# Attention: products with V and with ones bunched two steps at a time, three step buffers of P, O and sums copied out of PSUM by ScalarE

### What is the reference?

```python
att = jnp.einsum('bhqd,bhkd->bhqk', q, k) / math.sqrt(HEAD_DIM)
causal = jnp.triu(jnp.ones((s, s), dtype=bool), k=1)
att = jnp.where(causal[None, None, :, :], jnp.float32(-1000000000.0), att)
att = jax.nn.softmax(att, axis=-1)
out = jnp.einsum('bhqk,bhkd->bhqd', att, v)
```

### Which lines change?

P gets three step buffers in place of two. The products with V and with ones run after the last job of every second step, for the two steps before: first V for both steps, then ones for both. ScalarE copies the sums and then O from PSUM to SBUF (raw), and VectorE normalises from there; the next half's products wait for those copies and no longer for the normalised O. The first turn of rows of a group stands after 22 tiles (ROW_AT) where it stood after 16. For the first group 32 tiles are made ahead of the jobs and the other 16 with jobs 0 to 15; its second turn of rows comes at job 15, and the tiles of the second group begin there. The buffer of shift rows is single, and waits that counted buffers (NO) are renumbered.

```diff
-    NS, NA, NO = 3, 3, 1
+    NS, NA, NP = 3, 3, 3
     STEPS = [(half, k) for half in range(NCH) for k in range(TT * (half + 1))]
     JOBS = len(STEPS) * HG
     TILES = [(h, t, 0) for h in range(HG) for t in range(TT)]
     TILES += [(h, t, part) for h in range(HG) for t in range(TT, NQT) for part in range(2)]
     N_LOW = HG * TT
-    TURN_AT = 2
-    FROM, TO, NORM_AT = 3, 46, 4
+    HEAD, OWN = 32, 16
+    FROM, TO = 3, 46
     NQ, QUADS = 3, NHG * B
-    ROW_JOBS = (N_LOW, len(TILES) + 1)
+    ROW_AT = 22
+    ROW_JOBS = (ROW_AT, len(TILES) + 1)
     RING = len(TILES) + len(ROW_JOBS)
     K_ROWS = 3 * HD
     K_ALL = K_ROWS + 2
...
         top1 = s.sb("top1", [P, HG, TT, 2])
         topm = s.sb("topm", [P, HG, TT])
         shift = s.sb("shift", [P, NCH, TT, HG, 2])
-        shift_rows = s.sb("shift_rows", [2 * HG, NQ, NCH, CH])
-        p = s.sb("p", [P, 2, HG, CH])
+        shift_rows = s.sb("shift_rows", [2 * HG, NCH, CH])
+        p = s.sb("p", [P, NP, HG, CH])
         sums = s.sb("sums", [P, CH])
         inv = s.sb("inv", [P, CH // HD])
         rec = s.sb("rec", [P, CH])
         oT = s.sb("oT", [P, B, L])
+        raw = s.sb("raw", [P, 2, CH])
         zeros = s.sb("zeros", [P, Z_ROWS // P, D])
         ps_s = s.ps("ps_s", [P, NS, CH])
         ps_a = s.ps("ps_a", [P, NA, CH])
-        ps_o = s.ps("ps_o", [P, NO, CH])
-        ps_l = s.ps("ps_l", [P, NO, CH])
+        ps_o = s.ps("ps_o", [P, CH])
+        ps_l = s.ps("ps_l", [P, CH])
 
         consts, small_ok, rows_of_ones_ok, cast_ok, z_ok, w_in = (s.sem(n) for n in (
             "consts", "small_ok", "rows_of_ones_ok", "cast_ok", "z_ok", "w_in"))
         s_full, exp_ok, a_full, top_ok, topm_ok, first_ok, shift_ok, r_full, rows_ok = (s.sem(n) for n in (
             "s_full", "exp_ok", "a_full", "top_ok", "topm_ok", "first_ok", "shift_ok", "r_full", "rows_ok"))
-        pv_ok, turned_ok, inv_ok, rec_ok, norm_ok = (s.sem(n) for n in ("pv_ok", "turned_ok", "inv_ok", "rec_ok", "norm_ok"))
+        pv_ok, raw_ok, turned_ok, inv_ok, rec_ok, norm_ok = (s.sem(n) for n in (
+            "pv_ok", "raw_ok", "turned_ok", "inv_ok", "rec_ok", "norm_ok"))
         z_out = s.pool_dma_sem("z_out")
         qk_in = [s.sems(f"qk_in{n}_", HG) for n in range(NQ)]
         v_in, o_out = s.sems("v_in", NQ), s.sems("o_out", B)
...
         width = [CH - span(k // HG)[0] for k in range(JOBS)]
-        upto = lambda k: len(TILES) * sum(width[FROM:k + 1]) // sum(width[FROM:TO])
-
-        def tiles_ahead(k):
-
-            return range(upto(k - 1), upto(k)) if FROM <= k < TO else range(0)
+
+        def upto(k, first):
+            return len(TILES) * sum(width[first:k + 1]) // sum(width[first:TO]) if k >= first else 0
+
+        def tiles_ahead(g, k):
+
+            if g + 1 == QUADS or k >= TO:
+                return range(0)
+            if g:
+                return range(upto(k - 1, FROM), upto(k, FROM))
+            lead = 6 if k >= OWN - 1 else 0
+            return range(max(upto(k - 1, OWN), lead * (k >= OWN)), max(upto(k, OWN), lead))
+
+        def tiles_own(g, k):
+
+            return range(HEAD + k, HEAD + k + 1) if g == 0 and k < OWN else range(0)
+
+        def turns_own(g, k):
+
+            return k == (2 if g else OWN - 1)
 
         def ring(j):
 
-            return j + (j >= N_LOW)
+            return j + (j >= ROW_AT)
 
         def bank(g, r):
...
                 if r in ROW_JOBS:
                     pe.wait_ge(rows_ok, Z + g * NCH + ROW_JOBS.index(r) + 1)
                 else:
-                    pe.wait_ge(top_ok, Z + g * len(TILES) + r - (r > N_LOW) + 1)
+                    pe.wait_ge(top_ok, Z + g * len(TILES) + r - (r > ROW_AT) + 1)
 
             def tile(g, j):
                 h, t, part = TILES[j]
...
                 half, kb = STEPS[step]
                 lo, hi = span(step)
                 if kb == 0:
-                    pe.wait_ge(norm_ok, Z + g * NCH + half + 1)
+                    pe.wait_ge(raw_ok, Z + (g * NCH + half) * 2)
                 if step == 0:
                     pe.wait_ge(v_in[b], Z + loads * 16)
                 pe.wait_ge(exp_ok, Z + NS + g * JOBS + (step + 1) * HG)
                 for h in range(HG):
                     r = slice(h * HD, (h + 1) * HD)
-                    dst = (ps_l if sums else ps_o)[r, half % NO, lo:hi]
-                    last = nc.tensor.matmul(dst, ones[:, :] if sums else v_rows[:, b, kb, r], p[:, step % 2, h, lo:hi],
+                    dst = (ps_l if sums else ps_o)[r, lo:hi]
+                    last = nc.tensor.matmul(dst, ones[:, :] if sums else v_rows[:, b, kb, r], p[:, step % NP, h, lo:hi],
                                             start=(kb == 0), stop=(kb == (half + 1) * TT - 1))
                 last.then_inc(pv_ok, 1)
 
             pe.wait_ge(consts, Z + 32)
-            for j in range(len(TILES)):
-                if j == N_LOW:
+            for j in range(HEAD):
+                if j == ROW_AT:
                     turn_rows(0, 0)
                 tile(0, j)
             pe.wait_ge(cast_ok, Z + 2)
...
                     if k % (TT * HG) == 0 and k // (TT * HG) < NCH:
                         pe.wait_ge(shift_in[n_buf][k // (TT * HG)], Z + loads * HG * 16)
                     score(g, k)
-                    if k == TURN_AT:
+                    for j in tiles_own(g, k):
+                        tile(g, j)
+                    if turns_own(g, k):
                         turn_rows(g, 1)
-                    if g + 1 < QUADS:
-                        for j in tiles_ahead(k):
-                            if j == N_LOW:
-                                turn_rows(g + 1, 0)
-                            tile(g + 1, j)
-                    if h % 2 and step:
-                        weigh(g, step - 1, h == 3)
-                    elif h % 2 and g:
-                        weigh(g - 1, len(STEPS) - 1, h == 3)
+                    for j in tiles_ahead(g, k):
+                        if j == ROW_AT:
+                            turn_rows(g + 1, 0)
+                        tile(g + 1, j)
+                    if h == HG - 1 and step % 2 == 0 and (step or g):
+                        done, end = (g, step) if step else (g - 1, len(STEPS))
+                        for sums in (False, True):
+                            for last in (end - 2, end - 1):
+                                weigh(done, last, sums)
             for sums in (False, True):
-                weigh(QUADS - 1, len(STEPS) - 1, sums)
+                for last in (len(STEPS) - 2, len(STEPS) - 1):
+                    weigh(QUADS - 1, last, sums)
 
         @block.scalar
         def _(act):
...
             nc.scalar.copy(mask_b[:, :], mask[:, CH - P:CH]).then_inc(cast_ok, 1)
 
             def read_rows(g, half):
-                b, loads = slot(g)
                 act.wait_ge(r_full, Z + NCH + g * NCH + half + 1)
-                act.wait_ge(shift_in[b][half], Z + (loads - 1) * HG * 16)
-                nc.scalar.copy(shift_rows[:, b, half, :], ps_a[0:2 * HG, bank(g, ROW_JOBS[half]), :]).then_inc(rows_ok, 1)
+                if g:
+                    n_buf, loads = slot(g - 1)
+                    act.wait_ge(shift_in[n_buf][half], Z + loads * HG * 16)
+                nc.scalar.copy(shift_rows[:, half, :], ps_a[0:2 * HG, bank(g, ROW_JOBS[half]), :]).then_inc(rows_ok, 1)
+
+            def read_out(g, half):
+                act.wait_ge(pv_ok, Z + (g * len(STEPS) + (len(STEPS) if half else TT)) * 2)
+                act.wait_ge(norm_ok, Z + g * NCH + half)
+                nc.scalar.copy(raw[:, 1, :], ps_l[:, :]).then_inc(raw_ok, 1)
+                nc.scalar.copy(raw[:, 0, :], ps_o[:, :]).then_inc(raw_ok, 1)
 
             read_rows(0, 0)
             for g in range(QUADS):
...
                     lo, hi = span(step)
                     act.wait_ge(s_full, Z + g * JOBS + k + 1)
 
-                    if h == 0 and (step or g):
-                        act.wait_ge(pv_ok, Z + (g * len(STEPS) + step - 1) * 2)
-                    nc.scalar.activation(p[:, step % 2, h, lo:hi], ps_s[:, k % NS, lo:hi], ACT.Exp, scale=SCALE).then_inc(exp_ok, 1)
-                    if k == TURN_AT:
+                    if h == 0 and (step >= NP or g):
+                        act.wait_ge(pv_ok, Z + ((g * len(STEPS) + step - NP) // 2 * 2 + 2) * 2)
+                    nc.scalar.activation(p[:, step % NP, h, lo:hi], ps_s[:, k % NS, lo:hi], ACT.Exp, scale=SCALE).then_inc(exp_ok, 1)
+                    if turns_own(g, k):
                         read_rows(g, 1)
-                    if g + 1 < QUADS and N_LOW in tiles_ahead(k):
+                    if ROW_AT in tiles_ahead(g, k):
                         read_rows(g + 1, 0)
+                    if k == HG - 1 and g:
+                        read_out(g - 1, 1)
+                    if k == (TT + 1) * HG - 1:
+                        read_out(g, 0)
+            read_out(QUADS - 1, 1)
 
         @block.vector
         def _(dve):
-            nc.vector.nop().then_inc(norm_ok, NO)
```

(40 more changed lines are left out.)

### Where does the old version spend its time?

One profiled execution on the slowest core, in us unless ns is written; L12 is line 12 of the kernel. 1 busy time (PEld: TensorE's weight loads), 2 busy tenths in 40 slices (PEclk: granted clock), 3 DMA queues, 4 the chain that ended last, 5 costly groups with the idle time before them and its releaser, 6 DMA issues. The chain is left out here.

```text
span 3108.8 us, 31679 instructions
## 1 busy us (share of the span) xinstructions
PE 2315.9 (74%) x9729; PEld 1344.4 (43%) x9729; DVE 1850.7 (60%) x2341; ACT 990.1 (32%) x1419; POOL 974.2 (31%) x550
## 2 busy tenths in 40 slices
PE   7999657666666666666299598799997799159992
PEld 3444222222222222245256276344443577159991
DVE  4777689999999999965400243556552611224443
ACT  3545233333332332321111111244444211036661
POOL 1111266666666666600300200100000021233435
PEclk9999889999999998988699799699998799679996
DMA  3443477757757756554600434635331611367876
GB/s 140 156 156 147 173 224 222 227 152 233 217 157 217 226 164 222 162 182 159 230 11 20 160 152 173 167 114 173 121 119 56 244 42 42 143 233 277 278 264 248
DMA packets 245271, 528.90 MB, mean 170 GB/s; under 512 B 22724, under 2 KB 77140, under 8 KB 244532
## 3 DMA queue, kind: packets, MB, share of 16 engines
q1 hardware_dynamic: 233028, 486.23, 47.3%
q0 software_dynamic: 12144, 41.43, 3.5%
HBM read 367.75 MB, written 159.57 MB: 170 GB/s over the span
## 5 line engine op out<-in xcount | busy, mean ns | idle before, releaser
L596 POOL TENSOR_TENSOR scan_inp<-scan_du,scan_b_bc 128x1024 f32<-128x1024 f32 x256 | 600.8, 2351 | 374.2 <-DVE scan_h L611 313.7
L611 DVE TENSOR_TENSOR_SCAN scan_h<-scan_decay,scan_inp 128x1024 f32<-128x1024 f32 x256 | 582.0, 2278 | 36.6 <-POOL scan_inp L596 36.2
L673 PE MATMUL scan_ps_y<-scan_hc,scan_ident 128*128 128x512 f32 x1024 | 513.6, 625 | 76.2 <-DVE scan_y L623 76.2
L582 ACT ACTIVATE scan_decay<-scan_delta,scan_a_cur 128x1024 f32<-128x1024 f32 x256 | 286.1, 1118 | 639.5 <-DVE scan_h L611 639.5
L655 PE MATMUL scan_ps_c<-scan_cs,scan_sel 96*128 96x512 bf16 x512 | 160.4, 396 | 269.6 <-DVE scan_hc L635 236.6
L635 DVE TENSOR_TENSOR scan_hc<-scan_h,scan_ps_c 128x1024 f32<-128x1024 f32 x256 | 306.0, 1195 | 46.5 <-PE scan_ps_c L655 46.5
L673 PEld LDWEIGHTS scan_ps_y<-scan_hc,scan_ident 128*128 128x128 f32 x1024 | 203.1, 200 | 256.6 <-issue 137.3
L1513 ACT ACTIVATE att_p<-att_ps_s 128x512 f32<-128x512 f32 (+3 forms) x384 | 177.8, 490 | 216.8 <-PE att_ps_s L1442 140.4
L655 PEld LDWEIGHTS scan_ps_c<-scan_cs,scan_sel 96*128 96x128 bf16 x512 | 34.2, 100 | 478.4 <-DVE scan_hc L635 422.0
L2311 DVE TENSOR_TENSOR moe_wgu_lo<-moe_wgu,moe_wgu_hi 128x1024 fp32r<-128x1024 f32 x62 | 73.2, 1222 | 208.6 <-ACT moe_wgu_hi L2236 208.6
L1536 DVE CUSTOM_DVE_ANT_0 att_junk<-att_ps_a,att_mask 128x128 f32<-128x128 f32 (+3 forms) x256 | 121.6, 487 | 116.9 <-PE att_ps_a L1419 116.4
(11 more groups left out here) (298 smaller groups left out, 4560.7 us busy)
## 6 DMA issues: line engine op xcount, KB each, us to landing
scan_b_bc<-s_b SPq DMA_DIRECT2D x256, 512.0 KB, 10.8
s_xs<-att_zeros POOLq DMA_DIRECT2D x31, 512.0 KB, 6.5
moe_xs<-s_xs SPq DMA_DIRECT2D x31, 512.0 KB, 5.4
moe_wgu<-in_wg SPq DMA_DIRECT2D x31, 512.0 KB, 3.9
moe_wgu<-in_wu SPq DMA_DIRECT2D x31, 512.0 KB, 4.8
moe_wd<-in_wd SPq DMA_DIRECT2D x31, 512.0 KB, 4.7
s_ys<-moe_y SPq DMA_DIRECT2D x31, 512.0 KB, 5.0
scan_cs<-s_c SPq DMA_DIRECT2D x48, 256.0 KB, 16.3
```

What stands on the lines that cost most here:

```text
L582: nc.scalar.activation(decay[:, n % RD, :], delta[:, b, :], ACT.Exp, scale=a_cur[:, b, n:n + 1]).then_inc(exp_ok, 1)
L596: nc.gpsimd.tensor_tensor(inp[:, n % R, :], du[:, b, :], b_bc[:, k, :], ALU.mult).then_inc(inp_ok, 1)
L611: nc.vector.tensor_tensor_scan(h[:, n % NH_, :], decay[:, n % RD, :], inp[:, n % R, :], 0.0, ALU.mult, ALU.add).then_inc(scan_ok, 1)
L673: last = nc.tensor.matmul(ps_y[:, half * 512:half * 512 + 512], ident[:, :], hc[:, n % R, half * 512:half * 512 + 512], start=(n == 0), st ...
```

### What were the times without the change?

| what | us |
|---|---|
| time, median of 3 executions | 3130.51 (3117.69 to 3137.50) |
| the profiled execution, its own time | 3110.52 |
| its span in the profile | 3108.8 |
| attention in that span, first tiles to last O | about 1960 to 2395 |
| TensorE busy, whole span | 2315.9 (74%) |
| VectorE busy, whole span | 1850.7 (60%) |
| ScalarE busy, whole span | 990.1 (32%) |

### Faster or slower?

New time over old: 0.992, so faster.

The changed kernel takes 3101.16 us (median of 10 executions, 3094.84 to 3107.76); beside it the kernel before took 3127.86 us (10 executions, 3111.70 to 3138.83). The ratio is 0.992, 95% interval 0.9897 to 0.9942: 0.8% faster. The profiled execution of the changed kernel took 3101.45 us, its span is 3099.7 us.

What follows compares the result with a forecast made beforehand. The prediction took TensorE to bound attention, with its idle time and switches as what could be saved. Its terms, 22.7 + 12.7 + 22 - 20, gave about 38 us saved and a forecast of 3092 us, within 3066 and 3122.

Steps and rivals of the forecast that it cites:

- TensorE sets the pace in attention: Attention stage, about 430 us: in a slot of 52 us TensorE is busy 47.46 us, VectorE 30.70, ScalarE 23.72.
- 35.4 us of stops leave the path: TensorE in attention: the stop before the shift rows are turned, 22.7 us, and before a new O, 12.7 us, both go.
- six tiles between the last maximum and the turn: At the turn of the shift rows: six tiles after the last row maximum were to remove the stop of 22.7 us.
- 144 switches fewer are worth 22 us, up to 30: TensorE in attention: bursts with V or ones fall from 192 to 48, saving 22 us, up to 30 with slower first scores.
- The head, where fewer tiles are made first: Sixteen first tiles leave the head, at clock 0.50: 5 us gained, the same lost to the first group's later second turn.
- 20 us are given back: Between bursts in attention: TensorE waits up to 1.4 us for VectorE's 10 or 11 tiles; 20 us lost over 48 bursts.
- The 0.63 us for each maximum: VectorE's time per tile between bursts in attention, taken as 30.70 us for 48 tiles.
- the bad case: Attention: each of 48 bursts stalls 2 us and the clock falls; 96 us lost against some 65 won, about 3160 us.
- the outcome given most weight: Whole kernel: faster by over 1%, chance 0.60; within 1% had 0.33, slower by over 1% had 0.07.
- The gains: Attention: the terms won, 22.7 us at the turn, 12.7 us at a new O and 22 us from fewer bursts.

### Why the gain came out at 27 us

The main cause: the change took two stops of TensorE out and made two others. Attention is paced by TensorE, and in the kernel before it stood still twice in each group of heads, 3.05 us at the turn of the shift rows and 1.50 us at a new O. In the changed kernel it stands still 1.93 and 2.05 us, waiting for a free tile bank while VectorE normalises a half in one piece of 2.4 us. With the products bunched, no product with V or ones is due in that time, and three tile banks last less long than the piece. With that piece alone moved into the burst (the stretch in which TensorE makes only products with V and with ones, and VectorE was idle for up to 4.78 us), the kernel took 3051.99 us (ratio to the kernel before 0.9786, 0.9732 to 0.9839) where the changed one took 3101.16 us (0.992, 0.9897 to 0.9942): the new stops with what follows them cost 49 us by the times, about 1.3% by the ratios, 47.2 us in attention. What the change kept is, by these figures, in the main the saved switches between kinds of product, worth some 22 us: a second profile of the kernel before, of an execution of 3121.24 us, has attention 20.3 us longer than the changed kernel (451.4 against 431.1), with nearly as much in stops (4.55 and 4.26 us in a middle group) and at half clock (some 108 and 112 us).

Step by step, as the prediction had it:

- *TensorE sets the pace in attention.* Right. With the stops out it is busy 255.68 of 260 us.
- *35.4 us of stops leave the path.* The two waits do leave the list, but they stood behind one thing in the trace, the normalising piece on VectorE, and the change let it hold TensorE at another place. The reason given for the stop at the turn, six tiles between the last maximum and the turn, was wrong: with the products not bunched, putting the turn back to tile 16 cost 3.6 us in attention (medians 3082.02 against 3075.90) and brought back a stop of 0.80 us, where it was 0.39, and not 3.05. What removed the rest, by the order in the traces, is that VectorE now makes the shift before it normalises; no run changed that order alone.
- *144 switches fewer are worth 22 us, up to 30.* Right. Where no long stops stand in the way in either kernel, bunching is worth 22.0 us in attention (405.9 without it, 383.9 with it and the normalising piece moved) and 24 us by the medians (3075.90 and 3051.99); a burst of four full-width products takes 3.57 us where separate ones took 0.99 to 1.00 us each, some 0.4 us less for three switches. The Trainium skill, "TensorEngine Tiling (Array Packing)", section Tiling Modes, says that a change of the tiling mode, unlike a change of tile, drains the engine; the trace agrees so far as it shows a cost, about 0.13 us for each time that TensorE goes from the full array to the four column groups and back.
- *The head, where fewer tiles are made first, gains 5 us, and as much is lost at the second turn of the first group.* About right: ScalarE's first exponential starts at 1976.2 us in place of 1981.2 (the first tile at 1949.6 in place of 1950.9), and in the first group the changed kernel has stops of 1.92 us at that turn and 1.82 us for the shift rows behind it, 3.7 us together.
- *20 us are given back, because VectorE's maxima pace TensorE between bursts.* This step failed, in size and in place. 49 us were given back. The 0.63 us for each maximum, taken from 30.70 us of busy VectorE for 48 tiles in 52 us of the kernel before, spread the normalising pieces evenly over the tiles; the maxima alone keep VectorE busy for 25.16 us of it, 0.52 us each, and the pieces come in one go. The maxima alone do not pace TensorE: with all of them as before and only the normalising piece moved, the longest stop of a middle group is 0.28 us. Cutting every maximum to 0.29 us left stops of 1.26 and 1.38 us behind the piece.
- *Half clock, the head apart, enters only the bad case.* It belonged in the sum of both kernels. Over 2060 to 2320 us the granted clock was 0.96 and 0.90 in two profiles of the kernel before, 0.92 in the changed one, 1.00 without bunching and 0.99 with the piece moved. Over all of attention it was 0.91 and 0.88 in the two profiles of the kernel before, which have the same stops: some 79 and 108 us at half clock, 29 us more, and attention is 11.3 us longer, about 0.4 us for each. It was 0.87 in the changed kernel and 0.93 with the piece moved, some 112 and 54 us at half clock. By that rate these 58 us more are some 23 us, an estimate from one pair of profiles; 24 us are the stops themselves (six middle groups of 4.26 us against 0.28). Together that is about the 47.2 us by which the changed kernel's attention is the longer of the two. The Trainium skill, "TensorE: Matmul & The Clock Gate", section "A second HAM failure mode: psum-queue depth-cycling", describes a matmul loop that cycles through PSUM banks and loses throughput as short idles let the clock swing between its two levels; the trace agrees, with products of 1.94 us behind a stop, at a granted clock of 0.50, that take 1.07 us later, at 1.00.

The sum came to 38 us and 26.7 were measured; the range held, but the outcome given most weight, faster by over 1%, did not come: it was 0.8%. That the number came so near is in part luck, as two misses went against each other. The gains were put too low, 57 us: with the normalising piece moved the same change shows some 70 us against the kernel before (3051.99, and 3122.10 beside it). What is given back was put far too low, 20 us where 49 were measured.

### What carries over to other kernels?

When a wait is removed, look at what its releaser was doing: if one long piece on another engine stood behind it, the wait comes back at the next thing that engine owes, unless the piece moves. Bunching work on the bounding engine takes away what used to cover such pieces, so place them inside the bunch, where the other engine is idle. Where stops are followed by a lower granted clock, count that time with the stops, on both sides of the sum.

### What did the runs show of the hardware?

One kernel, unchanged, ran from 3101.64 to 3138.83 us, and its mean granted clock over the span went with it: 0.898 in an execution of 3101.64 us, 0.887 in one of 3138.29 us. The two profiles taken of it show the same stops in the same places and a different stretch at half clock behind them (a granted clock of 0.91 and 0.88 over attention). The kernels without long stops in the middle groups spread by 6.3, 11.0 and 2.4 us (without bunching, with the normalising piece moved, without bunching and with the earlier turn), but over four executions each, too few to show that they vary less; the changed kernel, with two long stops in a group, spread by 12.9 us over ten. One profile of a kernel with regular stops can so lie 17 us under its median, and a difference of two such profiles is not the difference of two medians.
